# An audio tower on one core: every attention operation gets its own lag in samples, queries are packed two heads to a tile, and the normalisations move to ScalarE

## Chip, cores and metric

The kernel runs on one core of one Trainium2 chip. The metric is the device time of one execution in microseconds (us). The engines are named as the profile names them: PE (TensorE matmuls), PEld (its weight loads), DVE (VectorE), ACT (ScalarE), POOL (GpSimd) and SP (SyncE, which here only issues DMAs).

## What is computed

64 samples of 256 rows by 192 features go through three blocks: a tokenizer that pools windows of 4 rows (stride 2, so 127 tokens a sample), an attention with 12 heads, and a mixture of 8 experts plus one shared expert. Cut to what matters:

```python
# tokenizer
A = tanh(x @ W_w.T + W_b + b)                 # 256 x 192 a sample
scores = A @ V_w + V_b                        # one score a row
w = softmax(scores[idx], axis=-1)             # idx: 127 windows of 4 rows
attended = einsum('bpl,bplt->bpt', w, x[idx])
h = attended @ P_w.T + P_b                    # 127 x 192
# attention on layernorm(h)
latent = hidden @ basis_w.T                   # 127 x 64
scores = einsum('bnr,hrs,bms->bhnm', latent, head_mats, latent) / 8
probs = softmax(scores)                       # 12 heads, 127 x 127
ctx = probs @ v                               # 16 columns a head
h = h + ctx
# experts on layernorm(h): top 2 of 8, and a shared one
h = h + y + z
```

## The kernel before

Every engine has its own program, written out by hand, and the engines meet at semaphores. Two stages follow each other. In the first, tokenizer and attention run as a software pipeline over samples: `walk(step)` calls one `step(it)` per engine for it = 0 to 70, and in a step each engine works at operations of samples it, it-1, ... it-8. The order of an engine's program inside the step is fixed, and the same in every step; at the head and the tail of the walk the operations whose sample is outside 0 to 63 are left out. In the second stage, the experts run in groups of four samples (lines 1116 to 1123 on PE).

The operations of the first stage that the change touches, per sample:

- Tokens: PE multiplies into `tok_bank` (`token_layer`, L970), ACT writes tanh to `th` in SBUF (L501), DVE multiplies `th` with `v_tok_s` and sums to a score a row (`score_token`, L682), SP shifts the scores by one partition (L289), DVE takes the window's maximum, difference, sum, reciprocal and weights (L707 to L732) and ACT the exponential (L479); POOL multiplies the loaded frames `wins` with the weights and adds them up (L350, L356, L365).
- Normalisations: DVE takes mean and variance (L645, L650), POOL 1/sqrt (L330, L332), DVE writes `xn` = (res - mean) x rstd (`normed`, L657), ACT its f16 part (L441), POOL the remainder (L338).
- Attention: everything is split in a high and a low f16 part. A head's query has 64 rows; the head matrices `head_hi` and `head_lo` hold each head twice, so that `queries` (L922) gives 128 rows, the query twice. ACT copies them to `q_a` (L432), DVE writes the remainder to `q_b` (L668). `max_scores` (L938) computes scores a first time with one matmul per head, DVE takes the row maxima (L693), POOL splits them in two f16 parts (L377 to L385), PE transposes them, and SP puts them as two more rows into `q_b` (L281). `scores` (L953) then gives scores less their maximum, ACT takes the exponential to `probs` (L452), and `weighted` (L982) multiplies with the values. DVE divides by the sum (`att`, L764) and POOL adds to `res` (L370).

A group of 4 heads is called u (0 to 2); `q_bank`, `max_bank` and `s_bank` are one PSUM bank each, used three times a sample in turn. `lat_bank` and `turn_bank` are shared by several small operations. Most SBUF tiles have two buffers.

During the first eleven steps DVE and ACT also prepare weights (`make_heads`, `split_attn`, `measure`, `HI_SPLITS`, `LO_SPLITS`), and POOL runs a `partition_all_reduce` twice (L324 before the walk, L393 at the end of step 4).

Of the kernel before, what the change touches and what calls it, by code (L numbers as in the profile page):

```python
# [36 lines left out]
F16 = mybir.dt.float16  # L37
# [6 lines left out]
PL, STRIDE = 4, 2  # L44
# [6 lines left out]
UW = U * P  # L51
E, TOPK, G = 8, 2, 4
# [6 lines left out]
LAST = B + 7  # L59
KT = D // 2  # L60

# [9 lines left out]
def on(n):  # L71

    return not isinstance(n, int) or 0 <= n < B


def later(n, k):

    return not isinstance(n, int) or n >= k
# [7 lines left out]
def walk(step):  # L86

    for it in range(LAST):
        step(it, it % 2)
# [7 lines left out]
def audio_tower(nc, x, x_t, w_tok, b_tok, v_tok, vb_tok, p_tok, attn_w, attn_vb, core, head_res,  # L97
                gate_w, gate_b, w1, w3, w2, eye, out):
    with ExitStack() as ctx:
# [30 lines left out]
        head_hi = sb("head_hi", [128, NH, 128], F16)  # L130
        head_lo = sb("head_lo", [128, NH, 128], F16)
# [3 lines left out]
        head_raw = stage[:, 0:NH * 128].rearrange("p (h s) -> p h s", h=NH)  # L135
        core_raw = stage[:, NH * 128:NH * 128 + 128]
        b_tok_s = stage[:, NH * 128 + 256:NH * 128 + 256 + D]
        head_sum = stage[:, NH * 128 + 128:NH * 128 + 256]
# [12 lines left out]
        zero = sb("zero", [128, 1])  # L151
        unshift = sb("unshift", [128, 1])
# [4 lines left out]
        th = sb("th", [128, 2, 2 * D])  # L157
        score = sb("score", [128, 2, PL])
        win_max = sb("win_max", [P, 1])
        win_d = sb("win_d", [P, PL])  # L160
        win_e = sb("win_e", [P, PL])
        win_z = sb("win_z", [P, 1])
        win_r = sb("win_r", [P, 1])
        win_w = sb("win_w", [P, 2, PL])
# [5 lines left out]
        mv = sb("mv", [P, 2, 2])  # L170
        after_stats = sb("after_stats", [P, 4])
        rstd = sb("rstd", [P, 2, 1])
        vpe = sb("vpe", [P, 2, 1])
        xn = sb("xn", [P, 2, D])
# [5 lines left out]
        lat_a = sb("lat_a", [128, 2, P], F16)  # L180
        lat_b = sb("lat_b", [128, 2, P], F16)
        vals = sb("vals", [P, 2, NH, HV])
        q_a = sb("q_a", [128, 2, NH * P], F16)
        attn_raw = q_a[:].rearrange("p a n -> p (a n)").bitcast(F32)[:, 0:3 * AW].rearrange("p (a n) -> p a n", a=3)
        q_b = sb("q_b", [128, 2, NH * P], F16)
        row_max = sb("row_max", [P, 2, NH])
        neg_max = sb("neg_max", [P, NH])
        max_hl = sb("max_hl", [P, 2, 2 * NH], F16)
        max_hlT = sb("max_hlT", [2 * NH, 2, P], F16)
        probs = sb("probs", [P, 2, UW])  # L190
        ctxT = sb("ctxT", [128, 2, NU * P])
        recip = sb("recip", [P, NH])
        att = sb("att", [P, 2, D])
# [21 lines left out]
        for name, width in sizes:  # L215
# [18 lines left out]
            "xT_in0", "xT_in1", "wins_in0", "wins_in1", "max_rows_in", "shifted_in",  # L234
# [5 lines left out]
            "tanh_done", "win_exp", "pooledT_copied", "h_copied", "lat_hi", "q_hi",  # L240
            "exp_done", "ctxT_copied", "z2T_copied",

            "score_part", "score_done", "win_max_done", "win_d_done", "win_z_done", "win_r_done",
            "win_w_done", "stats1", "mv1", "xn1", "stats2", "mv2", "xn2", "z1T_copied", "lat_lo",
            "val_done", "q_lo", "max_done", "maxT_copied", "recip_done", "att_done", "logits_copied",

            "vpe1", "rstd1", "z1_hi", "z1_done", "vpe2", "rstd2", "z2_hi", "z2_done", "lat_b_done",
            "prod_done", "half_done", "pooled_done", "neg_done", "max_hi", "max_hl_done", "res_done",
# [9 lines left out]
        def _(sp):  # L258
# [9 lines left out]
            def step(it, par):  # L268

                n, w, a, j = it, it - 1, it - 1, it - 5  # L270
                if on(n):

                    if later(n, 2):
                        sp.wait_ge(s["tok_psum"], n - 1)
                    sp.dma_start(xT[0:KT, par, :, :],
                                 x_t[n, :, :].rearrange("(t p) q -> p t q", t=2)
                                 ).then_inc(s["xT_in1" if par else "xT_in0"], 16)
                if on(j):

                    sp.wait_ge(s["maxT_copied"], j + 1)  # L280
                    sp.dma_start(q_b[R:R + 2, 1 - par, :].rearrange("r (h n) -> r h n", h=NH),  # L281
                                 max_hlT[:, 1 - par, :]).then_inc(s["max_rows_in"], 16)
                if on(a):


                    if later(a, 1):
                        sp.wait_ge(s["win_max_done"], a)
                    sp.wait_ge(s["score_done"], a + 1)
                    sp.dma_start(score[0:P, 1 - par, 2:4], score[1:128, 1 - par, 0:2]).then_inc(s["shifted_in"], 16)  # L289
                if on(w):  # L290


                    if later(w, 2):
                        sp.wait_ge(s["half_done"], w - 1)
                    sp.dma_start(wins[:, 1 - par, :, :].rearrange("p l d -> p (l d)"),
                                 windows(x)[w, :, :]).then_inc(s["wins_in0" if par else "wins_in1"], 16)
# [17 lines left out]
        def _(pool):  # L314

            for m, (place, value) in enumerate((
                    (xT[KT:KT + 1, :, 1, :], 1.0), (pooled[:, :, D:D + 1], 1.0), (vals[:, :, :, HD:HV], 1.0),
                    (q_b[R:128, :, :], 0.0), (lat_b[R:128, :, :], 0.0), (lat_b[R:R + 2, :, :], SHIFT),
                    (eps[:], 1e-5), (minus_half[:], -0.5), (zero[:], 0.0), (unshift[:], -1.0 / SHIFT))):
# [7 lines left out]
            def norm_scale(n, k, mv_done, vpe_done, rstd_done):  # L327

                pool.wait_ge(mv_done, n + 1)
                pool.tensor_tensor(vpe[:, k, :], mv[:, k, 1:2], eps[0:P, :], ALU.add).then_inc(vpe_done, 1)  # L330
                pool.wait_ge(vpe_done, n + 1)
                pool.tensor_tensor(rstd[:, k, :], vpe[:, k, :], minus_half[0:P, :],  # L332
                                   ALU.pow).then_inc(rstd_done, 1)
# [855 lines left out]
```

## Time and profile before

| | |
|---|---|
| median of 3 runs | 1198.31 us (1196.72 to 1199.6) |
| the profiled execution, its own time | 1198.38 us |
| its span, first to last instruction | 1196.6 us |
| mean granted TensorE clock | 0.977 of full speed |
| busy share of PE, DVE, ACT, POOL | 88%, 80%, 55%, 52% |
| bytes moved by DMA | 52.26 MB |

The profile is of one execution, taken by the hardware profiler. Busy time of PE includes the pipeline of its matmuls, whose ends are modelled, so matmuls that follow each other overlap in it. Idle time in front of an instruction is put down to what released it last.

### The profile page before, as it was taken

To read this page: it belongs to the slowest core of one execution; us is meant where nothing else is said; L and a number is where in the kernel's file an instruction comes from. 1 tells how busy PE (TensorE), PEld (TensorE's weight loads), DVE (VectorE), ACT (ScalarE), POOL (GpSimd) and SP (SyncE) were. 2 spreads that over 40 slices of the span, in tenths; PEclk is the share of its full clock that TensorE was granted. 3 is DMA by queue.
4 is the path that set the end of the run, shared out by engine and by line. 5 is a ranking of instruction groups with operands and counts; after the bars stand their busy time and mean duration, and the time that the engine had idled before them with its cause. 6 is when DMAs were issued, how large, how long until landed. Compare 5 with 4: busy or idle time off the path is not lost.

```text
span 1196.6 us, 29756 instructions
## 1 busy us (share of the span) xinstructions
PE 1053.4 (88%) x9760; PEld 748.1 (63%) x9760; DVE 957.4 (80%) x2725; ACT 654.8 (55%) x1450; POOL 622.2 (52%) x1004
## 2 busy tenths in 40 slices
PE   1758889899999999999999868999999999999992
PEld 1636677777777777777777534566666666666661
DVE  5759999999999999999999829966666666666662
ACT  0247777777777777777777733344444444444440
POOL 2437776776767766777777533333333333333331
PEclk9979999999999999999999969999999999999996
DMA  6211212221222222122121000000000000000000
GB/s 214 95 40 42 62 62 62 62 62 62 62 62 65 73 68 63 61 63 62 62 62 55 17 1 0 1 6 17 17 13 14 16 17 17 15 13 16 17 17 16
DMA packets 42697, 52.26 MB, mean 44 GB/s; under 512 B 12544, under 2 KB 33760, under 8 KB 42336
## 3 DMA queue, kind: packets, MB, share of 16 engines
q1 hardware_dynamic: 42592, 50.92, 13.8%
q8 instruction: 58, 0.95, 0.3%
q14 instruction: 47, 0.39, 0.1%
HBM read 44.21 MB, written 6.24 MB: 42 GB/s over the span
## 4 chain that ended last, share of the span: by engine, by line
PE 51%; DVE 27%; issue 11%; ACT 5%; DMA 2%; POOL 1%; SPq 0%; DVEq 0%; POOLq 0%; ACTq 0%
PE lat_b_ L893 8%; DVE xn L657 7%; PE tok_b L893 6%; PE max_b L893 6%; PE pool_b L893 6%; PE turn_b L893 6%; PE q_bank L893 5%; PE s_bank L893 5%; DVE row_max L693 4%; DVE q_b L668 4%; ACT q_a L432 3%; PE ctx_b L893 3%; PE turn_b L995 3%; PE ctx_b L983 2%; DVE res L810 1%
## 5 line engine op out<-in xcount | busy, mean ns | idle before, releaser
L412 POOL TENSOR_TENSOR q_b<-q_b,q_a 128x508 f16<-128x508 f32 x144 | 165.7, 1150 | 301.2 <-ACT q_a L541 301.2
L541 ACT ACTIVATE q_a<-q_b 128x508 f16<-128x508 f32 x144 | 90.2, 627 | 194.4 <-DVE q_b L798 192.8
L893 PE MATMUL max_b<-lat_a,q_a 128*127 128x127 f16 x768 | 81.3, 230 | 64.2 <-ACT q_a L432 63.5
L693 DVE TENSOR_REDUCE row_max<-max_b 127x4 f32<-127x508 f32 x192 | 130.2, 678 | 7.5 <-PE max_b L893 7.4
L452 ACT ACTIVATE probs<-s_bank,exp_scale 127x508 f32<-127x508 f32 x192 | 129.6, 675 | 5.6 <-PE s_bank L893 5.4
L668 DVE TENSOR_TENSOR q_b<-q_bank,q_a 64x508 f16<-64x508 f32 x192 | 128.2, 668 | 2.6 <-ACT q_a L432 2.6
L893 PE MATMUL tok_b<-w_tok_s,xT 96*128 96x192 f32 (+1 forms) x512 | 115.5, 352 | 15.7 <-DMA xT<-in_x_t 15.7
L893 PEld LDWEIGHTS max_b<-lat_a,q_a 128*127 128x127 f16 x768 | 68.8, 140 | 96.6 <-ACT q_a L432 94.7
L432 ACT ACTIVATE q_a<-q_bank 128x508 f16<-128x508 f32 x192 | 112.6, 587 | 4.3 <-PE q_bank L893 3.9
L657 DVE TENSOR_SCALAR xn<-res,mv,rstd 127x192 f32<-127x192 f32 x128 | 102.3, 799 | 14.3 <-POOL rstd L332 14.2
L893 PE MATMUL q_bank<-lat_a,head_hi 128*128 128x127 f16 x768 | 109.5, 223 | 1.2 <-DVE q_b L668 0.5
L893 PE MATMUL q_bank<-lat_a,head_lo 128*128 128x127 f16 x768 | 108.5, 222 | 0.0
L338 POOL TENSOR_TENSOR z<-xn,z 127x192 f16<-127x192 f32 x128 | 77.1, 602 | 58.6 <-ACT z L441 58.6
L350 POOL TENSOR_TENSOR wins<-wins,win_w 127x768 f32<-127x768 f32 x64 | 93.9, 1467 | 9.1 <-issue 6.9
L893 PEld LDWEIGHTS tok_b<-w_tok_s,xT 96*128 96x128 f32 (+1 forms) x512 | 85.3, 200 | 16.1 <-issue 13.8
L441 ACT ACTIVATE z<-xn 127x192 f16<-127x192 f32 x128 | 46.4, 363 | 85.3 <-DVE xn L657 85.1
L798 DVE SCALAR_TENSOR_TENSOR q_b<-turn_b,inner_scale,q_a 128x508 f32<-128x508 f32 x72 | 53.8, 747 | 48.8 <-PE turn_b L893 48.3
L798 DVE SCALAR_TENSOR_TENSOR q_b<-lat_b_,inner_scale,q_a 128x508 f32<-128x508 f32 x72 | 53.8, 747 | 48.8 <-PE lat_b_ L893 48.5
L682 DVE CUSTOM_DVE_ANT_0 th<-th,v_tok_s,vb_s 128x192 f32<-128x192 f32 x128 | 84.2, 658 | 0.1
L893 PEld LDWEIGHTS q_bank<-lat_a,head_hi 128*128 128x128 f16 x768 | 73.4, 98 | 12.0 <-issue 10.1
L893 PE MATMUL s_bank<-q_a,lat_a 128*127 128x508 f16 x192 | 76.8, 400 | 1.9 <-DMA q_b<-max_hlT 0.6
L893 PEld LDWEIGHTS q_bank<-lat_a,head_lo 128*128 128x128 f16 x768 | 76.1, 99 | 0.0
(178 smaller groups left out, 3071.2 us busy)
## 6 DMA issues: line engine op xcount, KB each, us to landing
wins<-in_x SPq DMA_DIRECT2D x64, 384.0 KB, 3.7
xT<-in_x_t SPq DMA_DIRECT2D x64, 192.0 KB, 3.4
out<-res SPq DMA_DIRECT2D x16, 381.0 KB
z2T<-in_w SPq DMA_DIRECT2D x2, 1728.0 KB, 9.2
score<-score SPq DMA_DIRECT2D x64, 1.0 KB
q_b<-max_hlT SPq DMA_DIRECT2D x64, 6.0 KB
z2T<-in_w SPq DMA_DIRECT2D x1, 864.0 KB, 5.4
stage<-in_head_res SPq DMA_DIRECT2D x1, 768.0 KB, 4.8
```

The lines of the kernel that those rows point to most:

```text
L338: pool.tensor_tensor(z[:, par, D:2 * D], xn[:, k, :], z[:, par, 0:D], ALU.subtract).then_inc(lo_done, 1)
L350: pool.tensor_tensor(wins[0:P, par, :, :], wins[0:P, par, :, :], win_w[:, par, :].unsqueeze(2).to_broadcast([P, PL, D]), ALU.mult).then_in ...
L412: pool.tensor_tensor(inner_lo[:, half_, :], inner[:, half_, :], inner_hi[:, half_, :], ALU.subtract).then_inc(s["inner_lo_done"], 1)
L432: act.activation(q_a[:, side, u * UW:(u + 1) * UW], q_bank[:, 0:UW], ACT.Copy).then_inc(s["q_hi"], 1)
L452: act.activation(probs[:, (side + u) % 2, :], s_bank[0:P, 0:UW], ACT.Exp, scale=exp_scale[0:P, :]).then_inc(s["exp_done"], 1)
L541: act.activation(inner_hi[:, half_, :], inner[:, half_, :], ACT.Copy).then_inc(s["inner_hi_done"], 1)
L657: dve.tensor_scalar(xn[:, k, :], res[:, n, :], mv[:, k, 0:1], rstd[:, k, :], ALU.subtract, ALU.mult).then_inc(xn_done, 1)
L668: dve.tensor_tensor(q_b[0:R, side, u * UW:(u + 1) * UW], q_bank[0:R, 0:UW], q_a[0:R, side, u * UW:(u + 1) * UW], ALU.subtract).then_inc(s[ ...
L682: dve.tensor_tensor_reduce(out=th[:, side, cols], in0=th[:, side, cols], in1=v_tok_s[:], scale=1.0, scalar=vb_s[:, 0:1], op0=ALU.mult, op1 ...
L693: dve.tensor_reduce(row_max[:, side, u * U:(u + 1) * U], max_bank[0:P, 0:UW].rearrange("p (h m) -> p h m", h=U), AX.X, ALU.max).then_inc(s ...
L798: dve.scalar_tensor_tensor(inner[:, half_, :], banks[2 + half_][:, 0:GW], inner_scale[:], silu[:, half_, :], ALU.mult, ALU.mult).then_inc( ...
L893: return pe.matmul(out_, lhsT, rhs, start=start, stop=stop)
```

## The change

The walk over steps and the one fixed order per engine are kept, but every operation gets a lag of its own, so that the walk has 79 steps (`LAST = B + 15`) in place of 71. Seven things are done together:

1. **Lags.** The order in each engine's step is a new list (shown below for three engines), and a sample takes up to 15 steps to pass.
2. **Packed queries.** `head_hi` and `head_lo` hold six pairs of two heads in place of twelve heads held twice. A query matmul now gives two different heads in 128 rows, so a group u needs 4 matmuls in place of 8, and the copies of ACT and DVE are 128x254 in place of 128x508 and 64x508. `max_scores` uses `lat_d`, the latent set twice on the diagonal of a 128x254 tile, with 2 matmuls of 254 columns in place of 4 of 127. `scores` still wants each query's two copies in `q_a` and its remainder in `q_b`: SP now makes them with six DMAs a sample from SBUF to SBUF, and one more for `lat_b`.
3. **Three buffers** (`RING`) for `lat_a`, `lat_b`, `q_a` and `q_b`. To make room, `probs` and `ctxT` lie in the tile `stage`.
4. **Unnormalised frame weights.** POOL multiplies the frames with `win_e`, the exponential itself; its sum goes as the bias column through the projection, and ACT divides while it copies `res` out of PSUM (`copy_h`). DVE's difference and weights are gone.
5. **Normalisations on ScalarE.** ACT computes res x rstd + shift with both as operands a partition; POOL computes the shift, and the 1/sqrt of two samples in one instruction.
6. **tanh in PSUM**: ACT writes it back to `tok_bank`, and DVE's score reads it there.
7. The row maxima are split on DVE in place of POOL, and the attention's sum is added by DVE out of PSUM in place of POOL (`residual`).

```diff
-LAST = B + 7
+LAST = B + 15
+LAG = 4
+RING = 3
...
-        head_raw = stage[:, 0:NH * 128].rearrange("p (h s) -> p h s", h=NH)
+        head_raw = stage[:, 0:NH * R].rearrange("p (h s) -> p h s", h=NH)
...
+            def spread_hi(n):
+
+                if on(n):
+                    sp.wait_ge(s["q_hi"], NU * (n + 1))
+                    for r in (0, R):
+                        for c in (0, 1):
+                            sp.dma_start(q_a[r:r + R, n % RING, c * QW:(c + 1) * QW],
+                                         q_pair[c * R:(c + 1) * R, n % 2, :]).then_inc(s[f"spread{n % RING}"], 16)
+
+            def spread_lo(n):
+
+                if on(n):
+                    sp.wait_ge(s["q_lo"], NU * (n + 1))
+                    for c in (0, 1):
+                        sp.dma_start(q_b[0:R, n % RING, c * QW:(c + 1) * QW],
+                                     q_lows[c * R:(c + 1) * R, n % 2, :]).then_inc(s[f"spread{n % RING}"], 16)
...
-                pool.tensor_tensor(rstd[:, k, :], vpe[:, k, :], minus_half[0:P, :],
-                                   ALU.pow).then_inc(rstd_done, 1)
...
+                    pool.tensor_tensor(rstd[:, n % 2, :], vpe[:], minus_half[0:P, :].to_broadcast([P, 2]),
+                                       ALU.pow).then_inc(s["rstd_done"], 1)
...
+                    act.activation(tok_bank[:, 0:2 * D], tok_bank[:, 0:2 * D], ACT.Tanh).then_inc(s["tanh_done"], 1)
...
+                    act.activation(xn1[:, n % 2, :], res[:, n, :], ACT.Identity, bias=shift[:, n % 2, 0:1],
+                                   scale=rstd[:, n % 2, 0:1]).then_inc(s["xn1"], 1)
...
-                dve.tensor_scalar(xn[:, k, :], res[:, n, :], mv[:, k, 0:1], rstd[:, k, :],
-                                  ALU.subtract, ALU.mult).then_inc(xn_done, 1)
...
+                    dve.tensor_tensor(q_lows[:, n % 2, cols], q_bank[:, 0:2 * P], q_pair[:, n % 2, cols],
+                                      ALU.subtract).then_inc(s["q_lo"], 1)
...
-                    for h in range(U):
-                        o = q_bank[:, h * P:(h + 1) * P]
-                        mm(o, head_hi[:, u * U + h, :], lat_a[:, side, :], stop=False)
-                        last = mm(o, head_lo[:, u * U + h, :], lat_a[:, side, :], start=False)
...
+                    for k in range(2):
+                        o = q_bank[:, k * P:(k + 1) * P]
+                        mm(o, head_hi[:, 2 * u + k, :], lat_a[:, n % RING, :], stop=False)
+                        last = mm(o, head_lo[:, 2 * u + k, :], lat_a[:, n % RING, :], start=False)
...
+                        pe.wait_ge(s[f"max_rows{n % RING}"], 16 * turn)
+                        pe.wait_ge(s[f"lat_b{n % RING}"], 16 * turn)
+                        pe.wait_ge(s[f"spread{n % RING}"], 16 * 6 * turn)
```

The three waits at the end stand in front of `scores(0, n)`.

The order on three engines, in the middle of the walk. SP before, a little over one step (`wins` are the frames, `xT` the tokens, `max_hlT` the rows of maxima):

```order
L295 DMA wins<-in_x 128x768
L275 DMA xT<-in_x_t 96x2x256
L281 DMA q_b<-max_hlT 2x12x127
L289 DMA score<-score 127x2
L295 DMA wins<-in_x 128x768
```

SP now, one step and the first transfer of the next:

```order
L275 DMA xT<-in_x_t 96x2x256
L305 DMA q_a<-q_pair 64x762 x4
L313 DMA q_b<-q_lows 64x762 x2
L284 DMA wins<-in_x 128x768
L320 DMA q_b<-max_hlT 2x12x127
L297 DMA lat_b<-lat_a 64x127
L291 DMA score<-score 127x2
L275 DMA xT<-in_x_t 96x2x256
```

Four transfers a step have become eleven, and the rows of maxima stand behind the frames. DVE before, the stretch from the attention's division to the window's difference:

```order
L758 RECIPROCAL recip<-turn_b 127x12
L764 TENSOR_TENSOR att<-turn_b,recip 127x192
L693 TENSOR_REDUCE row_max<-max_b 127x4
L644 MEMSET after_stats 127x1
L645 BN_STATS stats<-res 127x6
L649 MEMSET after_stats 127x1
L650 BN_AGGR mv<-stats 127x2
L693 TENSOR_REDUCE row_max<-max_b 127x4
L668 TENSOR_TENSOR q_b<-q_bank,q_a 64x508
L702 TENSOR_TENSOR lat_a<-lat_b_,lat_a 64x127
L707 TENSOR_REDUCE win_max<-score 127x1
L657 TENSOR_SCALAR xn<-res,mv,rstd 127x192
```

DVE now, from the same division on:

```order
L891 RECIPROCAL recip<-turn_b 127x12
L897 TENSOR_TENSOR turn_b<-turn_b,recip 127x12x16
L834 BN_AGGR mv<-stats 127x2
L906 TENSOR_TENSOR res<-turn_b,res 127x192
L800 TENSOR_REDUCE win_top<-score 127x1
L914 BN_STATS stats<-res 127x6
L859 TENSOR_TENSOR q_lows<-q_bank,q_pair 128x254
L922 BN_AGGR mv<-stats 127x2
L866 TENSOR_REDUCE row_max<-max_b 127x2x2
L840 TENSOR_TENSOR lat_a<-lat_b_,lat_d 64x127
L876 TENSOR_SCALAR max_hl<-row_max 127x12
L883 SCALAR_TENSOR_TENSOR max_hl<-row_max,max_hl 127x12
```

`xn` has left DVE, the two halves of `max_hl` and the addition to `res` have come, and operations that need each other stand apart, with one of another sample between them. ACT now, the first part of a step (`stage` holds `probs`; the two `res` operands are the normalisations):

```order
L574 ACTIVATE q_pair<-q_bank 128x254
L620 ACTIVATE z2<-res,shift,rstd 127x192
L611 ACTIVATE xn2<-res,shift,rstd 127x192
L554 ACTIVATE lat_d<-lat_b_ 64x127
L594 ACTIVATE stage<-s_bank,exp_scale 127x508
L559 ACTIVATE lat_d<-lat_b_ 64x127
L566 ACTIVATE lat_a<-lat_b_ 64x127
L500 ACTIVATE tok_b<-tok_b 128x384
L526 ACTIVATE res<-pool_b,win_r 127x192
```

Before, ACT had no normalisation with operands a partition: it copied the finished `xn` to `z`, twice a step. The copies of the latent (`lat_d` twice) and of `res` out of `pool_b` have changed or come with them.

## Rows read from the trace of the kernel before

**Rows 1.** The page: busy time of each engine, share, instructions.

```profile
PE 1053.4 (88%) x9760; PEld 748.1 (63%) x9760; DVE 957.4 (80%) x2725; ACT 654.8 (55%) x1450; POOL 622.2 (52%) x1004
```

**Rows 2.** Windows: busy us of PE, PEld, DVE, ACT, POOL; clock; DMA share; GB/s.

```profile
300.00:400.00 100.00, 91.34 (x1067) 72.64 (x1066) 95.48 (x311) 72.81 (x186) 70.37 (x135) 1.00 0.23 67
```

**Rows 3.** Timeline of SP, one step: start, us on its queue, transfer.

```profile
405.75 0.62 SPq L289 DMA_DIRECT2D score<-score  x1
406.41 0.80 SPq L295 DMA_DIRECT2D wins<-in_x  x1
407.25 0.42 SPq L275 DMA_DIRECT2D xT<-in_x_t  x1
410.20 0.68 SPq L281 DMA_DIRECT2D q_b<-max_hlT  x1
415.46 0.62 SPq L289 DMA_DIRECT2D score<-score  x1
```

**Rows 4.** Tiles over the whole span: ns min/median/max, first and last start.

```profile
L657 DVE TENSOR_SCALAR xn<-res,mv,rstd x128: 360/378/1611, 36.7 to 702.9; 127x192 f32<-127x192 f32 x128
L682 DVE CUSTOM_DVE_ANT_0 th<-th,v_tok_s,vb_s x128: 399/654/1335, 20.9 to 657.9; 128x192 f32<-128x192 f32 x128
L295 SPq DMA_DIRECT2D wins<-in_x x64: 342/788/3437, 22.7 to 659.3; - x64
```

**Rows 5.** Groups by line and shape, 200 to 600 us (41 steps): busy, mean ns.

```profile
L693 DVE TENSOR_REDUCE row_max<-max_b 127x4 f32<-127x508 f32 x123 | 83.5, 678 | 1.6 <-PE max_b L893 1.6
L452 ACT ACTIVATE probs<-s_bank,exp_scale 127x508 f32<-127x508 f32 x123 | 83.0, 675 | 0.0
L668 DVE TENSOR_TENSOR q_b<-q_bank,q_a 64x508 f16<-64x508 f32 x124 | 82.8, 667 | 0.0
L432 ACT ACTIVATE q_a<-q_bank 128x508 f16<-128x508 f32 x123 | 72.3, 587 | 0.0
...
L657 DVE TENSOR_SCALAR xn<-res,mv,rstd 127x192 f32<-127x192 f32 x82 | 65.7, 802 | 0.0
...
L332 POOL TENSOR_TENSOR rstd<-vpe,minus_half 127x1 f32<-127x1 f32 x82 | 44.9, 548 | 6.4
...
L441 ACT ACTIVATE z<-xn 127x192 f16<-127x192 f32 x82 | 29.7, 363 | 43.7 <-DVE xn L657 43.7
...
L461 ACT ACTIVATE pooledT<-pool_b 128x254 f32<-128x254 f32 x41 | 15.7, 382 | 9.1 <-PE pool_b L1021 9.1
...
L764 DVE TENSOR_TENSOR att<-turn_b,recip 127x192 f32<-127x192 f32 x41 | 14.6, 357 | 1.4
...
L732 DVE TENSOR_SCALAR win_w<-win_e,win_r 127x4 f32<-127x4 f32 x41 | 9.4, 229 | 1.4
```

**Rows 6.** The chain that ended last, some of PE's pieces: start, us.

```profile
405.34 0.45 PE q_bank L893 x8
405.79 0.43 PE s_bank L893 x2
406.22 0.34 PE ctx_b L983 x8
```

**Rows 7.** DMA issues: transfer, count, KB each, us from issue to landing.

```profile
wins<-in_x SPq DMA_DIRECT2D x64, 384.0 KB, 3.7
```

**Rows 8.** Timeline of DVE: the last weight measure before the second all-reduce.

```profile
43.42 1.94 DVE L582 TENSOR_REDUCE amax<-z2T 128x1 f32<-128x1728 f32 x1
```

**Rows 9.** The chain that ended last, in the start-up and at the experts' start.

```profile
12.85 2.76 DVE stage L587
...
21.84 2.44 DMA score<-score
...
56.10 0.21 POOL max_hl L385
...
69.53 0.18 POOL vpe L330
...
706.45 2.28 PE tok_b L893 x5
```

More of the change, by code:

```diff
@@ L51 @@
 UW = U * P
+NP = NH // 2
+QW = NP * P
 E, TOPK, G = 8, 2, 4
@@ L266, in _, with load_tokens @@
             sp.dma_start(core_raw, core).then_inc(s["head_params"], 16)
[L268 to L270 removed]
+            def load_tokens(n):
                 if on(n):
[L273 removed]
+                    if n >= 2:
                         sp.wait_ge(s["tok_psum"], n - 1)
[L275 removed]
+                    sp.dma_start(xT[0:KT, n % 2, :, :],
                                  x_t[n, :, :].rearrange("(t p) q -> p t q", t=2)
[L277 to L296, printed above, removed]
@@ L423, in _, with tanh @@
         def _(act):
-            def step(it, par):
-                n1, n2, n3, n4, n5, n6, n7, n8 = (it - back for back in range(1, 9))
-                odd = 1 - par
-                def query_hi(u, n, side):
-                    if not on(n):
-                        return
+            def tanh(n):
+                if on(n):
+                    act.wait_ge(s["tok_psum"], n + 1)
+                    act.activation(tok_bank[:, 0:2 * D], tok_bank[:, 0:2 * D], ACT.Tanh).then_inc(s["tanh_done"], 1)
@@ L906, in norm_transposes, with token_layer @@
                 return last
-            def step(it, par):
-                n1, n2, n3, n4, n5, n6, n7, n8 = (it - back for back in range(1, 9))
-                odd = 1 - par
-                def queries(u, n, side):
-                    if not on(n):
-                        return
-                    if u == 0 and is_number(n, 0):
+            def token_layer(c, n):
+                if on(n):
+                    if c == 0:
+                        if n == 0:
+                            pe.wait_ge(s["consts"], 10)
+                            pe.wait_ge(s["tok_ready"], 1)
+                        pe.wait_ge(s[f"xT_in{n % 2}"], 16 * (n // 2 + 1))
+                        if n >= 1:
+                            pe.wait_ge(s["score_done"], n)
+                    for tile, k in enumerate((KT, KT + 1)):
+                        last = mm(tok_bank[:, c * D:(c + 1) * D], xT[0:k, n % 2, tile, c * 128:(c + 1) * 128],
+                                  w_tok_s[0:k, tile, :], start=(tile == 0), stop=(tile == 1))
+                    if c == 1:
+                        last.then_inc(s["tok_psum"], 1)
@@ L917, in queries @@
+            def queries(u, n):
+                if on(n):
+                    if u == 0 and n == 0:
                         pe.wait_ge(s["heads_ready"], 1)
@@ L934, in max_scores, with weighted @@
+            def weighted(u, n):
+                if on(n):
+                    pe.wait_ge(s["exp_done"], NU * n + u + 1)
                     if u == 0:
                         pe.wait_ge(s["val_done"], n + 1)
-                    else:
-                        pe.wait_ge(s["max_done"], NU * n + u)
-                    for h in range(U):
-                        c = (u * U + h) * P
-                        last = mm(max_bank[0:P, h * P:(h + 1) * P], q_a[:, side, c:c + P], lat_a[:, side, :])
-                    last.then_inc(s["max_psum"], 1)
```

855 lines of the change are left out of this document (492 added, 363 removed).

## Prediction

> **What bounds the kernel now.** I read the page first, then windows by stage, then the chain of waits, then groups and single tiles. The page's shares hide two stages: PE is busy 88% of the span and DVE 80% [rows 1]. The experts begin at 706.45 us [rows 9] and end with the span at 1196.6: 490.2 us that the change doesn't touch. With the 1.8 us that lie outside the span (1198.38 less 1196.6) that is 492.0 us as before. Everything else is the walk over samples.
>
> In its steady part a step takes 9.70 us: SP issues the shift of the scores at 405.75 and again at 415.46, always in the same place of a step [rows 3]. A window of 100 us there has PE busy 91.34, DVE 95.48, ACT 72.81 and POOL 70.37 us at a granted clock of 1.00 [rows 2]; times 9.70/100 that is PE 8.86, DVE 9.26, ACT 7.06 and POOL 6.83 us a step. So DVE sets the step, and PE is close behind. One DVE operation stands out: `xn` takes 378 ns in the median and 1611 at most [rows 4], 802 in the mean [rows 5], for always the same 127x192. The long ones lie beside POOL's multiplication of the frames. `z` waits for `xn` for 43.7 us in 41 steps [rows 5].
>
> **DVE after.** Out go: two `xn` of .80 [rows 5], 1.60 us; the difference and the weights of a window, .23 each by the `win_w` row [rows 5], .46; four small memsets, which I leave uncounted. The three query remainders shrink from 64x508 (.667) to 128x254. Between `att` (192 columns, .357) and .667 (508) [rows 5] 254 columns cost .357 + 62/316 x .310 = .42, so 3 x .25 = .75 go. In come the two parts of the maxima, .23 each (again the `win_w` row), .46, and the addition to `res`, 192 columns, .36. Net -1.99: 9.26 becomes 7.27. The score out of PSUM can cost its minimum now or its median (.40 to .65, [rows 4]); I count no gain. If POOL holds up the small new operations as it holds `xn`, they lie in the chain of the maxima and could cost some .7 more: 8.0 at the top. DVE then no longer sets the step.
>
> **ACT after.** It has 7.06. Three copies of queries fall from .587 to .382 (a 128x254 row is `pooledT`) [rows 5]: -.62. Two copies `z` of .363 give way to three normalisations with two operands a partition. No row shows two. One operand makes .675 of .587 at 508 columns [rows 5], so .09 each, and .363 + .18 = .54 is my price. From below it is .363 (operands free), from above .675 (no 192 columns should cost more than 508 with one). So 3 x .54 - .73 = +.89, between +.36 and +1.30. Two more latent copies of 64x127 cost at most a `z` each; at .26 they add .52 (from below nothing, from above .73). Sum 7.06 - .62 + .89 + .52 = 7.85, at most 8.47. That is near, but copies of one form now stand back to back, where they overlap.
>
> ACT buys DVE's relief here: +.89 there for -1.60 on DVE. Left on DVE, the normalisations would make it 7.27 + 1.60 = 8.87, and it would bound again. The Trainium skill, "ScalarE: Activation LUTs", section "Rules for kernel authors", tells authors to put additions and multiplications on VectorE and not on ScalarE. In the free case the trace agrees (378 ns on DVE against my .54), in the mean beside POOL it does not (802). By the rule the move would be a loss, by the rows a gain of 1.60 - .89 = .7 a step in the sum of both engines.
>
> **PE after.** Queries take eight matmuls in .45 us, three times a step [rows 6]; four take half: -.68. The other matmuls have as many columns as before (the packed maxima 2 x 254 in place of 4 x 127). 8.86 - .68 = 8.18. Busy time of PE counts the modelled ends too; summed up without them (pieces as queries .45, scores .43, weighted .34 [rows 6]) a step needs some 7.5 to 7.9. With the share of 95% that the bounding engine now reaches, that is 7.9 to 8.3. I take 8.18: PE becomes the bound.
>
> **POOL after.** It loses the splitting of maxima, the addition to `res` and one of two calls of the power, and gains a cast and two shifts. The power of two elements costs between .548 (one element [rows 5]) and twice that, so nothing is added at the worst: at most 6.83, and no bound.
>
> **SP after.** Score .62, frames .80, tokens .42 and rows of maxima .68 make 2.52, with .04 between transfers (406.37 to 406.41 [rows 3]): for eleven .44. The seven new ones cost s each, and no row has their form (64 rows, SBUF to SBUF): .42 from below, .80 from above. I take .62, the other SBUF-to-SBUF row of about one partition width. 2.96 + 7 x .62 = 7.3; .42 gives 5.9, .80 gives 8.56, which would be the bound. The rows of maxima now stand behind the frames, which land after 3.7 us [rows 7] where a shift of scores needs 2.44 [rows 9]. They are split a whole step ahead of the scores, and three buffers of `q_b` let the next sample's spreads start early, so I cost the wait at nothing; without that cover it would be up to 3.7 - 2.4 = 1.3 a step.
>
> **Head and tail.** The head matrices are half as large, so `stage` at 2.76 us [rows 9] halves (1.4), and so do two more passes over the same tile, the two halves' splits and a load; I put all of it at 6.6 us, an estimate with 1.4 as its one sure part. Today POOL's second all-reduce is queued behind the maxima of sample 0 (56.10), and POOL resumes at 69.53, 13.2 us later [rows 9], while the last weight measure had ended at 45.36 [rows 8]. Now no maximum is on POOL: 45.4 - 6.6 + 13.2 = 52. Then four steps that are still part-filled, some 21 us, 56 full steps T, and 14 steps of draining. The drain now lasts 47.8 us (the last shift was issued at 658.62, the experts begin at 706.45), for seven steps; the longer tail has thinner steps, and I put it at 62, between 50 and 80. So the time is 52 + 21 + 62 + 492 + 56 T = **627 + 56 T**. T = 8.18 gives 627 + 458 = **1085**.
>
> **Rivals.**
> PE bound, the forecast: T from 7.8 to 8.5, 1064 to 1103. Chance .54.
> Better: PE's pieces follow without gaps and the tail is short. T = 7.5, 1047. For it speak pieces of 7.5; against it that no engine now passes 95%. Chance .13.
> SP bound: the spreads cost what the frames cost, s = .80. T = 8.6, 1109. For it, the frames' median .788; against it, .42 for the tokens [rows 3], which are from DRAM as the frames are. Chance .15.
> ACT bound: both upper prices hold, 8.47, and ACT reaches 95% as DVE does: T = 8.87, 1124. For it, the chain already runs through `z` and `q_a`; against it, back-to-back copies. This is where the page's rule on ScalarE would lead if a normalisation costs .675 there. Chance .10.
> Slower than before: SP's queue grows, since a spread can cost far more than any median. The time of before is reached at T = (1198.4 - 627)/56 = 10.2, that is 2.96 + 7 s = 10.2, s = 1.03. The frames took 3437 ns once [rows 4], which speaks for it; medians of .42 to .79 against it. s = 1.1 gives T = 10.7 and 1226. Chance .05.
> No change: the lags add so much head and tail, or the step keeps its 9.7 for a reason that I haven't seen (a shared bank, a turn of a buffer): T = 10.2 with the same sum. Against it, that the two engines above 9 both get less work. Chance .03.
>
> **How the numbers follow.** A measurement of this kernel can tell .2% from no change (1196.72 to 1199.6 over three). Faster than that are the first four cases, .92; the same .03; slower .05. The range leaves out the last two and the far side of the best: 1046 to 1126.
>
> **What would show it.** In the middle of the walk the shift of the scores every 8.2 us; PE over 95% busy, DVE near 88%, ACT near 90%. SP's spreads at .6 each. No row over .6 us among normalisations on ACT; the new maxima on DVE at .23. POOL resuming near 52, and the experts near 593 (1085 - 492 = 593). Wrong would be: spreads at .8 or more with SP's queue full, ACT over 95%, or PE waiting a good part of a step for `spread` or `max_rows`.

## The result and the profile after

The changed kernel takes 1095.51 us (median; 1094.62 to 1096.53), against 1197.51 before in the same comparison: ratio 0.9148, 95% interval 0.913 to 0.9166. The forecast was 1085, with 1046 to 1126 as its range.

The page's row of busy time, and the window from 200 to 500 us (columns as in [rows 2]):

```profile
PE 999.4 (91%) x8608; PEld 701.7 (64%) x8608; DVE 796.2 (73%) x2405; ACT 670.2 (61%) x1578; POOL 552.1 (50%) x820
```

```profile
200.00:500.00 300.00, 297.41 (x3132) 234.81 (x3133) 248.64 (x923) 268.99 (x740) 212.46 (x368) 1.00 0.57 150
```

PE is busy 99% of the window, DVE 83%, ACT 90%, POOL 71%. Before, DVE led with 95% [rows 2]. The bound has passed from DVE to PE. The step is read from SP's queue again, here its timeline of one step (start, us on the queue, transfer):

```profile
406.33 0.63 SPq L291 DMA_DIRECT2D score<-score  x1
407.00 0.79 SPq L275 DMA_DIRECT2D xT<-in_x_t  x1
408.78 2.39 SPq L305 DMA_DIRECT2D q_a<-q_pair  x4
411.22 1.25 SPq L313 DMA_DIRECT2D q_b<-q_lows  x2
412.51 0.59 SPq L284 DMA_DIRECT2D wins<-in_x  x1
413.14 0.69 SPq L320 DMA_DIRECT2D q_b<-max_hlT  x1
413.88 0.49 SPq L297 DMA_DIRECT2D lat_b<-lat_a  x1
414.41 0.63 SPq L291 DMA_DIRECT2D score<-score  x1
```

The shift of the scores comes at 406.33 and 414.41. From sample 12 (120.36) to sample 63 (534.94) that is 8.13 us a step in place of 9.74. SP has its eleven transfers on hand for 6.8 us of it, and waits about one us in front of the spreads, which cost .60 each. Its waits from 200 to 550 us (us in total, times, longest us):

```profile
SPq L305 <- ACT q_pair L574: 35.2, 39, 1.9
```

Groups by line and shape from 200 to 550 us (columns as in [rows 5]):

```profile
L859 DVE TENSOR_TENSOR q_lows<-q_bank,q_pair 128x254 f16<-128x254 f32 x131 | 54.5, 416 | 7.4 <-ACT q_pair L574 6.5
L574 ACT ACTIVATE q_pair<-q_bank 128x254 f16<-128x254 f32 x131 | 48.8, 373 | 1.0
L790 DVE CUSTOM_DVE_ANT_0 dot<-tok_b,v_tok_s,vb_s 128x192 f32<-128x192 f32 x83 | 33.9, 408 | 1.3
L410 POOL TENSOR_TENSOR rstd<-vpe,minus_half 127x2 f32<-127x2 f32 x43 | 30.9, 718 | 3.8 <-POOL vpe L398 0.6
L620 ACT ACTIVATE z<-res,shift,rstd 127x192 f16<-127x192 f32 x43 | 23.6, 548 | 0.0
L611 ACT ACTIVATE xn<-res,shift,rstd 127x192 f32<-127x192 f32 x43 | 23.4, 543 | 0.0
L883 DVE SCALAR_TENSOR_TENSOR max_hl<-row_max,max_hl 127x12 f16<-127x12 f32 x43 | 8.7, 203 | 1.5
L876 DVE TENSOR_SCALAR max_hl<-row_max 127x12 f16<-127x12 f32 x43 | 7.5, 175 | 1.3
```

Some of PE's waits in the same stretch (us in total, times, longest). A weight load (PEld) that waits holds up the matmul (PE) behind it, so where both rows name the same place they show one standstill and aren't added (in a run below both start at 407.01, after waits of 1.44 and 1.25 us):

```profile
PEld s_bank L1075 <- ACT stage L594: 8.7, 37, 0.8
...
PEld s_bank L1075 <- DMA q_b<-max_hlT: 3.3, 5, 0.8
PE s_bank L1075 <- DMA q_b<-max_hlT: 2.3, 4, 0.6
```

The only DMA that PE waits for is the rows of maxima: 3.3 us in 350 by its weight loads, 2.3 by its matmuls.

### The profile page after: what moved, and what is told of

It reads as the page before. It is cut to its first block, busy times and chain, and to the rows that moved or that the text cites. A ratio compares the mean times of both kernels' runs of the same rounds, so it can differ in the third digit from the quotient of the medians.

```text
span 1093.6 us, 28349 instructions
## 1 busy us (share of the span) xinstructions
PE 999.4 (91%) x8608; PEld 701.7 (64%) x8608; DVE 796.2 (73%) x2405; ACT 670.2 (61%) x1578; POOL 552.1 (50%) x820
## 4 chain that ended last, share of the span: by engine, by line
PE 77%; DVE 7%; SPq 4%; DMA 4%; issue 4%; ACT 3%; POOL 1%; ACTq 0%; DVEq 0%; POOLq 0%
PE tok_b L1075 14%; PE s_bank L1075 10%; PE pool_b L1075 9%; PE max_b L1075 8%; PE lat_b_ L1075 8%; PE turn_b L1075 7%; PE q_bank L1075 6%; PE ctx_b L1222 5%; PE ctx_b L1075 3%; SPq L305 2%; PE pool_b L1120 2%; DMA q_b<-max_hlT 2%; DVE res L992 2%; PE turn_b L1233 2%; DMA xT<-in_x_t 1%
## 5 line engine op out<-in xcount | busy, mean ns | idle before, releaser
L1075 PE MATMUL tok_b<-w_tok_s,xT 96*128 96x192 f32 (+1 forms) x512 | 121.2, 364 | 29.2 <-DMA xT<-in_x_t 25.9
L594 ACT ACTIVATE stage<-s_bank,exp_scale 127x508 f32<-127x508 f32 x192 | 129.8, 676 | 6.7 <-PE s_bank L1075 5.4
L366 POOL TENSOR_TENSOR wins<-wins,win_e 127x768 f32<-127x768 f32 x64 | 94.0, 1468 | 11.0 <-issue 10.2
L859 DVE TENSOR_TENSOR q_lows<-q_bank,q_pair 128x254 f16<-128x254 f32 x192 | 79.9, 416 | 11.6 <-ACT q_pair L574 9.1
L1222 PE MATMUL ctx_b<-stage,vals 127*17 127x127 f32 x1536 | 79.5, 277 | 0.5 <-ACT stage L594 0.5
L672 ACT ACTIVATE q_a<-tok_b,power 128x508 f32<-128x508 f32 x72 | 49.2, 683 | 44.1 <-PE tok_b L1075 44.1
L574 ACT ACTIVATE q_pair<-q_bank 128x254 f16<-128x254 f32 x192 | 71.8, 374 | 5.5 <-PE q_bank L1075 3.6
L1075 PE MATMUL max_b<-lat_d,q_pair 128*127 128x254 f16 x384 | 73.9, 274 | 1.2 <-ACT q_pair L574 0.6
L1075 PE MATMUL s_bank<-q_b,lat_b 128*127 128x508 f16 x192 | 72.7, 379 | 0.0
L672 ACT ACTIVATE q_a<-pool_b,power 128x508 f32<-128x508 f32 x72 | 49.2, 684 | 38.2 <-PE pool_b L1075 38.2
L376 POOL TENSOR_TENSOR half<-wins 127x384 f32<-127x384 f32 x64 | 66.7, 1043 | 8.3 <-issue 7.7
```

Of the source, the lines that this page charges most:

```text
L366: pool.tensor_tensor(wins[0:P, n % 2, :, :], wins[0:P, n % 2, :, :], win_e[:, n % 2, :].unsqueeze(2).to_broadcast([P, PL, D]), ALU.mult).t ...
L574: act.activation(q_pair[:, n % 2, u * 2 * P:(u + 1) * 2 * P], q_bank[:, 0:2 * P], ACT.Copy).then_inc(s["q_hi"], 1)
L594: act.activation(probs[:, (n + u) % 2, :], s_bank[0:P, 0:UW], ACT.Exp, scale=exp_scale[0:P, :]).then_inc(s["exp_done"], 1)
L672: act.activation(silu[:, half_, :], banks[half_][:, 0:TB * P], ACT.Silu, scale=power[:, W1:W1 + 1]).then_inc(s["silu_done"], 1)
L859: dve.tensor_tensor(q_lows[:, n % 2, cols], q_bank[:, 0:2 * P], q_pair[:, n % 2, cols], ALU.subtract).then_inc(s["q_lo"], 1)
L1075: return pe.matmul(out_, lhsT, rhs, start=start, stop=stop)
```

## Experiments

The kernel before ran beside each group of runs (1197.65 to 1198.97); all times below are medians, and the changed kernel's is 1095.5.

**Query matmuls twice.** In `queries`:

```diff
-                    for k in range(2):
+                    for k in (0, 1, 0, 1):
```

> The changed kernel with every query matmul done twice into the same place (the result is the same; PE gets 4 matmuls more, three times a step). Theory PE: PE is the bound, busy 98.7 to 100% of the middle of the walk, step 8.13 us. Four query matmuls take .22 to .23 us, so a step gets .68 longer: 8.8, and the run 56 to 64 x .68 = 38 to 44 us longer, 1134 to 1139 us. Theory queue: what sets the step is the loop over SP (copy of the queries on ACT, six spreads, rows of maxima, scores), which stands in the chain of waits; then PE has some room and the run gets less than 15 us longer.

Measured: 1127.52 (1127.07 to 1128.22), +32. The window from 200 to 500 us:

```profile
200.00:500.00 300.00, 300.00 (x3345) 245.09 (x3346) 232.50 (x864) 259.67 (x693) 199.07 (x347) 1.00 0.54 140
```

PE has no idle time left; the step is 8.67. PE's busy time a step goes from 8.13 x .991 = 8.06 to 8.67, by .61, and .07 of it fills what stood idle. PE sets the step, as forecast; the size falls short of the forecast (1134 to 1139), since the matmuls cost .61 a step and not .68. The .54 by which the step grew, times 57 steps, gives 31 of the 32.

**Two more DMAs on SP.** A tile `spare` takes them:

```diff
+                    for c in range(2):
+                        sp.dma_start(spare[:, n % RING, c, :],
+                                     q_lows[0:R, n % 2, 64 * c:64 * c + 64]).then_inc(s[f"spread{n % RING}"], 16)
```

> The changed kernel with two small DMAs more per step on SP (64 rows of 128 bytes into a tile that nobody reads), behind the spreads. SP's transfers of a step take 6.84 us and some .3 between them, 7.1 of 8.13. With two more at .6 it is 8.4. Theory SP as second bound: the step becomes 8.4 to 8.5, run 1110 to 1118 us. Rival: SP's own wait for the queries is part of a loop, so that every us on the queue is already paid: step 9.4, run 1165. Third: the queue has more room than its row times say, no change.

Measured: 1148.88 (1147.2 to 1150.19), +53, a step of 9.03. PE's waits, 200 to 550 us:

```profile
PEld s_bank L1085 <- DMA q_b<-max_hlT: 29.2, 32, 1.7
PE s_bank L1085 <- DMA q_b<-max_hlT: 22.8, 26, 1.5
```

By the weight loads that is 29.2 us of waiting for the rows of maxima, against 3.3 in the changed kernel. SP itself now hardly waits for the queries any more, where it waited 35.2 us in the changed kernel:

```profile
SPq L306 <- ACT q_pair L584: 2.8, 7, 0.6
```

So the queue is full, and that is the theory of the second bound. Added up over its timeline from 200 to 550 us, SP's transfers take 324 of 350 us, and the gaps of .04 between them some 20 more. The theory's size was short because it added up usual rows, 8.4 a step; some last much longer (15 of 508 over 1 us, the longest 1.95; why isn't shown), and their mean adds up to 8.9. The step lost .9, not .3 and not the full 1.3. None of the three expectations met the size.

**Rows of maxima ahead of the frames.**

```diff
-                load_frames(it - 1)
                 spread_max(it - 8)
+                load_frames(it - 1)
```

> The changed kernel with SP issuing the rows of maxima ahead of the frames in place of behind them. In the middle of the walk PE waits for those rows 5.6 us in 350 (1.6%), and they land 2.90 us after their issue in the chain. Theory: the rows come .65 us earlier and these waits go: step 8.13 becomes 8.05 to 8.1, run 2 to 6 us faster, 1090 to 1093. Rival: the waits only move to another place, or the frames then come late for POOL: no change or slower.

Measured: 1089.64 (1088.32 to 1094.52), -6, a step of 8.06. PE is busy 299.65 of 300 us there, and its waits for the rows are gone from the list (the 5.6 us in the expectation adds two rows of one standstill; it was 2.3 to 3.3):

```profile
200.00:500.00 300.00, 299.65 (x3161) 236.91 (x3160) 248.93 (x934) 270.76 (x745) 213.95 (x371) 1.00 0.57 151
```

The prediction had costed the place behind the frames at nothing; it cost these 6 us. One of the four executions took 1094.52, so the size is rough; the same edit gains 4.8 in a second pair of runs further down (1085.94 to 1081.14).

**Normalisations back on DVE.** `first_norm` and `second_norm` are one `tensor_scalar` each on DVE, `z2` is copied from `xn2` on ACT, and POOL's two shifts are gone:

```diff
+                    dve.tensor_scalar(xn1[:, n % 2, :], res[:, n, :], mv[:, n % 2, 0, 0:1], rstd[:, n % 2, 0:1],
+                                      ALU.subtract, ALU.mult).then_inc(s["xn1"], 1)
...
+                second_norm(it - 12)
                 attention_recip(it - 10)
...
                 query_lo(0, it - 7)
+                first_norm(it - 6)
```

> The changed kernel with the two normalisations back on DVE (one tensor_scalar each, as before the change), ACT copying z2 from xn2; the shifts of POOL are gone. DVE is busy 83% of 8.13 us, 6.75 a step. Theory of the prediction: beside POOL's work a normalisation costs DVE .80 as before, 6.75 + 1.60 = 8.35, DVE is the bound again: step 8.6 to 8.8, run 1122 to 1135 us. Rival: with the free price of .38 DVE has 7.5 us, ACT loses 1.3, PE stays the bound, and the run stays within 3 us of 1095.5 or gets a little faster, so that moving them to ACT bought nothing here.

Measured: 1142.73 (1141.65 to 1143.68), +47, a step of 8.99. The groups:

```profile
L846 DVE TENSOR_SCALAR xn<-res,mv,rstd 127x192 f32<-127x192 f32 x39 | 35.0, 896 | 0.0
L896 DVE SCALAR_TENSOR_TENSOR max_hl<-row_max,max_hl 127x12 f16<-127x12 f32 x39 | 23.0, 589 | 1.3
L837 DVE TENSOR_SCALAR xn<-res,mv,rstd 127x192 f32<-127x192 f32 x39 | 14.5, 371 | 0.0
```

and PE's waits:

```profile
PEld lat_b_ L1169 <- issue: 20.5, 38, 0.5
PEld max_b L1088 <- DVE row_max L879: 9.6, 39, 0.3
...
PE lat_b_ L1169 <- DVE max_hl L896: 15.0, 38, 0.4
```

DVE is busy only 88% of the window, PE 94%. The direction is that of the theory, the reason isn't: DVE did not become full. By its weight loads PE stands .53 us a step in front of the transpose of the maxima (the third row is the same standstill) and .25 in front of the values, for a row maximum: .78 of the .86 us by which the step has grown. The transpose waits for the second half of the maxima, which stands behind a normalisation of 896 ns and itself takes 589 ns in place of 203.

Both long rows end within .12 us of an operation of POOL. In the changed kernel a shift stood on POOL between the power and the addition into `pooled` (L417), and another in front of the addition into `half` (L424). They are gone here, and each addition comes right behind what stood in front of the shift: the normalisation falls beside `half` in 42 of 45 steps (200 to 600 us), the second half of the maxima beside `pooled` in all 39 (200 to 550 us; in the changed kernel in 4 of 43). So this run changes POOL's order too, and not DVE's work alone.

**The second normalisation beside the first, in the middle of DVE's step.**

```diff
-                second_norm(it - 12)
                 attention_recip(it - 10)
...
                 query_lo(0, it - 7)
+                second_norm(it - 11)
                 first_norm(it - 6)
```

> The normalisations on DVE again, but the second one stands beside the first in the middle of DVE's step and not at its start. In the run with both on DVE the first took 371 ns and the second, at the start of the step, 868, and it stood in the chain from the row maxima to the latent, the halves of the maxima and PE's transpose; DVE was busy 88%, PE 94%. Theory place: DVE has room for 2 x .37, what cost 47 us was the place; the second now costs .37 to .5 and the run comes back to 1095 to 1105 us. Theory load: any .8 to 1.2 us more on DVE delay the maxima, wherever they stand, and the run stays above 1125.

Measured: 1110.6 (1109.68 to 1111.52), +15. Both normalisations now take .37, but the small operation is still held up; from the groups and PE's waits:

```profile
L896 DVE SCALAR_TENSOR_TENSOR max_hl<-row_max,max_hl 127x12 f16<-127x12 f32 x42 | 23.7, 563 | 1.4
```

```profile
PEld lat_b_ L1169 <- issue: 13.6, 40, 0.4
...
PE lat_b_ L1169 <- DVE max_hl L896: 7.4, 36, 0.3
```

The timelines of POOL and of DVE at one such place:

```profile
403.61 0.59 POOL L385 TENSOR_TENSOR pooled<-half 127x192 f32<-127x192 f32 x1
```

```profile
403.62 0.60 DVE L896 SCALAR_TENSOR_TENSOR max_hl<-row_max,max_hl 127x12 f16<-127x12 f32 x1
```

The operation begins with POOL's addition and ends with it, in 40 of 42 steps; in the changed kernel POOL's shift comes first, and the operation is through in .17, ahead of the addition. Place explains 32 of the 47 us. The remaining 15 show at the transpose: PE's weight loads wait there .32 us a step (13.6 in 42 steps) where the step has grown by .25, and the hold-up of the small operation (.39) covers it. It needn't be DVE's load that costs them: with the addition later on POOL they might go. That rival wasn't run.

**That, with the rows of maxima ahead of the frames** (the edits of both runs together).

> Both normalisations in the middle of DVE's step, as in the run that gave 1110.6, and the rows of maxima ahead of the frames on SP. With the normalisations at .37 each the chain no longer ran through DVE but through SP's queue: the copy of the queries, six spreads, the frames, 3.02 us for the rows of maxima, the scores. Theory: what is left of the loss, 15 us, is this loop. Rows that come .6 us earlier in a loop of two steps give some .3 a step, 56 x .3 = 17: 1093 to 1099 us, against 1089.6 for the same order with the normalisations on ACT. Rival: DVE itself (90% busy) delays PE in each step, and the order on SP buys no more than the 6 us that it bought before: 1103 to 1107.

Measured: 1113.53 (1110.85 to 1114.25). Theory and rival both fail: the order on SP buys nothing here. PE's waits show why:

```profile
PEld lat_b_ L1169 <- issue: 16.5, 42, 0.5
```

No wait for the rows of maxima is left; PE's weight loads wait .39 us a step at the transpose, for DVE's `max_hl`, which takes 591 ns in the mean, beside POOL's addition in all 42 steps. The chain of SP that I had read in one step of the run before was not the one that set its time.

**The kernel before with only the normalisations on ACT.**

```diff
+                    act.activation(xn[:, k, :], res[:, n, :], ACT.Identity, bias=shift[:, k, :],
+                                   scale=rstd[:, k, :]).then_inc(xn_done, 1)
...
-                dve.tensor_scalar(xn[:, k, :], res[:, n, :], mv[:, k, 0:1], rstd[:, k, :],
-                                  ALU.subtract, ALU.mult).then_inc(xn_done, 1)
```

> The kernel before with only the normalisations moved: ACT writes xn (res x rstd + shift) where DVE did, then copies z as before; POOL computes the shift. DVE loses 1.60 us a step (9.26 becomes 7.66), PE keeps 8.86, ACT gets 1.08 (8.1). Theory engines: the step was set by DVE's work, so it falls to what PE needs, 9.0 to 9.2, and the run to 1158 to 1170 us. Theory lags: without lags of its own for every operation the chain inside a step (variance, power, shift, normalisation, copy, remainder, transposes) sets the time, one engine waits for the next, and the step stays at 9.5 or more, the run above 1185 us; it may even be slower than before, since POOL's shift and ACT's second pass lengthen that chain.

Measured: 1218.15 (1217.29 to 1220.06), ratio 1.0167 (1.0151 to 1.0184): slower than before, a step of 10.07. DVE falls to 79% and PE to 89% busy. The chain of a step:

```profile
406.94 0.45 ACT xn L446
407.38 0.02 issue
407.41 0.37 ACT z L452
407.78 0.07 issue
407.85 0.37 POOL z L344
408.22 0.14 issue
408.36 0.22 POOL vpe L331
408.58 0.07 issue
408.65 0.55 POOL rstd L335
...
409.52 1.47 POOL wins L356
```

POOL is busy 74%, yet it stands in the ring: its fixed order puts the frames behind a remainder that waits for ACT in the same step. Relief of the fullest engine gave nothing in the old order. This agrees with the theory of lags, in its stronger form. The lags alone, without the other parts, weren't run.

**tanh into SBUF.**

```diff
-                    act.activation(tok_bank[:, 0:2 * D], tok_bank[:, 0:2 * D], ACT.Tanh)
+                    act.activation(th[:, n % 2, :], tok_bank[:, 0:2 * D], ACT.Tanh)
```

> The changed kernel with tanh written to SBUF and the score read there, as before the change (PE's next tokens then wait for the tanh and not for the score). In PSUM the score takes .408, in SBUF it took .65 in the median. Theory: DVE gets .5 us a step more (83 to 89%), and as with the normalisations each delay of DVE reaches PE through the maxima: 3 to 15 us slower, 1098 to 1111. Rival: PE is the bound and DVE has room: within 2 us, or faster because the bank is free earlier.

Measured: 1094.57 (1092.73 to 1096.32): no difference. The score reads SBUF in .435 in the mean, not in the .65 of before. Before, 81 of 83 scores (200 to 600 us) take over .6 us, and all of these begin beside POOL's work on the frames; in this run only 4 of 82 do, so the new order keeps them apart. This part of the change brought nothing that can be measured.

**Maxima over partitions on PE.** POOL's two `partition_all_reduce` go; PE transposes, DVE takes the maximum, PE spreads it. The splits and scales that need the maxima (`split_attn`, `scale_ffn`) move from the end of DVE's step to its start:

```diff
+                pe.transpose(q_bank[0:w, 256:384], amax[:, c0:c1], eye_s[:]).then_inc(s["amax_T"], 1)
+                pe.wait_ge(s["diag"], k + 1)
+                mm(q_bank[:, 384:384 + w], ones[0:w, :], diag[0:w, 0:w]).then_inc(s["amax_B"], 1)
...
+                link(dve.tensor_reduce(tops[0:w, :], q_bank[0:w, 256:384], AX.X, ALU.max))
+                dve.tensor_scalar(diag[0:w, 0:w], eye_s[0:w, 0:w], tops[0:w, :], None, ALU.mult).then_inc(s["diag"], 1)
```

> The changed kernel without POOL's two partition_all_reduce: PE transposes the maxima, DVE takes their maximum and PE spreads it over the partitions with a matmul by ones (the same values). In the changed kernel POOL does nothing between 39.05 and 53.45 but the reduction itself (.39), and the granted clock is .50 in the stretch behind it. Theory: that pause is paid in full and the clock falls because of it, so the run gets 12 to 16 us faster, 1080 to 1084. Rival: the tokens land late as well (8 us behind the experts' weights) and DVE prepares weights, so other things of the start-up take the place of the pause: less than 5 us, above 1090.

Measured: 1085.94 (1085.08 to 1086.76), -9.6, between the two. The shift of sample 4 comes 10.7 us earlier (44.09 for 54.83), but the next four steps take 31.0 us as against 29.9, though the granted clock reads 1.00 in all of them (.77 in the changed kernel).

**And the experts' weights later, in parts.**

```diff
-W1_MAX, W3_MAX, W2_MAX, FFN_MAX, FFN_SCALES = 1, 2, 3, 4, 5
+W1_MAX, W3_MAX, W2_MAX, FFN_MAX, FFN_SCALES = 5, 8, 10, 10, 11
...
+HI_SPLITS = {12: ("w2",), 14: (("w1", 0),), 16: (("w1", 1),), 18: (("w1", 2),), 20: (("w3", 0),),
+             22: (("w3", 1),), 24: (("w3", 2),)}
+LO_SPLITS = {13: "w2", 15: ("w1", 0), 17: ("w1", 1), 21: ("w3", 0), 23: ("w3", 1)}
```

> As the run before in this list, and the experts' weights are loaded in seven parts in steps 2 to 8 in place of three in steps 0 to 2, measured and scaled by step 11, and split one piece every second step from 12 to 24 in place of all in steps 6 to 11. Theory: the start-up's other delays are the tokens that land behind those loads (8.0 us in the chain) and the splits on ACT and DVE in steps 6 to 11; ACT (89% busy) and DVE (83%) have room for them later, so it is another 8 to 12 us faster, 1070 to 1075. Rival: the later splits of 1 to 1.5 us each stretch the full steps, where ACT and the loop over SP have little room, and give back what the start-up wins: within 3 us of the run before.

Measured: 1099.96 (1094.81 to 1106.88), 14 slower than the run without it. The rival holds, and more: the shift of sample 8 comes 4 us earlier (71.11 for 75.08), and each remainder then stands whole in the chain of a full step, behind a row maximum:

```profile
130.10 0.69 DVE row_max L866
130.79 2.00 DVE w_lo L780
```

DVE was idle 20% of the time from 120 to 220 us, but not at that place.

**Rows ahead and maxima on PE together.**

> Rows of maxima ahead of the frames, and the maxima over partitions on PE in place of POOL. The two alone gave 1089.6 and 1085.9 against 1095.5. Theory: one acts in every full step and the other in the start-up, so they add: 1095.5 - 5.9 - 9.6 = 1080, between 1078 and 1082. Rival: they share something (PE's clock behind the pause): above 1084.

Measured: 1081.14 (1079.29 to 1083.3), ratio 0.9025 (0.9008 to 0.9041): they add, and this version beats both kernels.

**That, with the splits earlier** (`HI_SPLITS` in steps 5 to 9, `LO_SPLITS` in 5 to 7).

> As the run before, with the splits of the experts' weights in steps 5 to 9 on ACT and 5 to 7 on DVE, in place of 6 to 11 and 7 to 11. In the start-up DVE and ACT are busy 4 and 3 us of 10, and in steps 9 to 11 each remainder of 1.5 us stands in the chain behind a row maximum. Theory: the remainders leave the chain, 3 to 7 us faster than the run before, 1073 to 1077. Rival: earlier they hold up the first samples as much, no difference, or slower by the ACT pieces of 1.1 us that stand together.

Measured: 1081.16 (1080.26 to 1082.27): no difference, the rival. The shift of sample 8 comes 5.8 us later (80.07 for 74.31) and that of sample 12 only 2.6 (110.85 for 108.28): most of what the splits cost at first they save later.

## Why the prediction was right, point by point

**The step.** PE as the bound at 8.18: measured 8.13 in the middle, 8.185 from sample 8 to 63; the run that doubles the query matmuls shows that they are paid for (.54 of their .61 a step). PE lost .80 a step (8.86 to 8.06), of which the packed queries, by that run, are .61 and not .68; where the other .2 comes from no run shows. Of the engines, PE has 8.06 (8.18 forecast), DVE 248.64/300 x 8.13 = 6.74 (7.27), ACT 7.29 (7.85), POOL 5.76 (at most 6.83). DVE is lower since the score took its minimum, .41, for which I had counted no gain (.52 of the .53). On ACT two errors nearly cancel: I counted two more latent copies where there is one (three of .26 to .27 for two, so .26 too much), and left out that the copy of `res`, which now divides, and the exponential each grow by .09. The rest is overlap: ACT's rows add up to 8.80 a step in place of 8.14, but its busy time to 7.29 in place of 7.06.

**Normalisations.** Price .54, measured .543 and .548. My reason for the gain was half right. On DVE they don't fill the engine: its share was 88 to 90%. The maxima come late, and PE waits for them. The Trainium skill, "ScalarE: Activation LUTs", section "Rules for kernel authors", would keep them on VectorE; single prices agree with it (.37 there, .54 on ACT), the kernel's time doesn't (+15 and +47 us). The other hold-up is told by the Trainium skill, "GPSIMD Engine Reference", section "Specifications": POOL shares its SBUF interfaces with DVE, with contention for DVE instructions with two SBUF inputs or in a 2-port mode. The traces agree for POOL's addition: the same 127x12 operation with two SBUF inputs takes 171 ns in the run with the rows ahead (order on DVE as in the changed kernel) and 563 to 591 where it falls beside the addition. They don't for every operation of POOL: in that run it took 170 and 173 ns in two steps in which POOL's power (127x2) lasted all through it. I had named this price (up to .7 a step) and not what decides over it: the moment at which it stands, which POOL's order sets as much as DVE's. So the 15 and 47 us are what the normalisations cost on DVE with POOL's order as it was in those runs; what they cost there at the best isn't shown.

**SP.** Spread .60 forecast at .62; sum 7.1 for 7.3. The sum was right, and the queue is no bound in the changed kernel. Two transfers more, 1.25 us a step, fill it and cost 53 us, since some rows then last far longer than usual. The wait for the rows of maxima, which I put at nothing, cost 6 us.

**Head and tail: where the 10.4 us lie.** The sum counted from POOL's restart, so I take its marks on POOL, at the addition into `half`. It is POOL's first operation in these early steps; later two short ones, .8 us together, come first. Lines of POOL's timeline:

```profile
37.59 1.47 POOL L366 TENSOR_TENSOR wins<-wins,win_e 127x768 f32<-127x768 f32 x1 [0.80 <-ACT win_e L509]
45.35 0.39 POOL L465 PARTITION_ALL_REDUCE amax_all<-amax  x1 [6.30 <-issue]
53.45 0.98 POOL L376 TENSOR_TENSOR half<-wins 127x384 f32<-127x384 f32 x1 [7.71 <-issue]
...
76.25 1.99 POOL L376 TENSOR_TENSOR half<-wins 127x384 f32<-127x384 f32 x1
...
536.82 1.01 POOL L376 TENSOR_TENSOR half<-wins 127x384 f32<-127x384 f32 x1
```

POOL resumes at 53.45 (forecast 52). The four part-filled steps take 22.8 us, to 76.25 (21). The 56 full steps take 460.6, to 536.82 (458), and the drain 66.2, to the experts at 603.03 (62). The experts take 490.6 (490.2), and 1.9 lie outside the span (1.8). So every term is a little short and none by much: 1.4, 1.8, 2.5, 4.2, .4 and .1 make the 10.4 us over the forecast, the drain the most.

Marked by SP's shift of the scores the same time looks otherwise: 29.9 us from sample 4 (54.83) to sample 8 (84.75), where 21 were forecast, then 450.2 to sample 63 and 68.1 to the experts. The shift stands 1.4 us behind that addition of its step at sample 4, 8.5 behind it at sample 8 and 6.1 to 6.7 in full steps, so a part of these 29.9 us is the pipeline filling up between the two marks. In that stretch stand these pieces of the chain that ended last:

```profile
59.14 1.65 PE tok_b L1075 x4
...
62.48 1.39 PE tok_b L1075 x4
...
74.62 2.97 DMA q_b<-max_hlT
```

Four token matmuls take 1.65 and 1.39 where they take .71 to .85 in full steps. From 50 to 60 us the granted clock is .50 (the level of 1.2 GHz), after a pause: PE was busy 1.5 us of these ten and 4.3 of the ten before. Yet the clock doesn't explain these pieces: in the run with the maxima on PE it reads 1.00 from 30 to 80 us, and pieces of 1.65 and 1.39 stand in its chain all the same. Why they are long there isn't shown. Then the first pass over SP, up to the rows of maxima, stands in the chain (70.20 to 77.59).

**Not tested.** The unnormalised weights, the packing itself and the three buffers weren't undone one by one, nor were the lags run alone. What each of them is worth of the 102 us isn't shown.

## What to carry to other kernels

When several engines are 80 to 95% busy, their busy sums give a floor. The rest is in the order: who waits for whom, at which place of a step. Work on an engine with idle time is free only at the place where that idle time lies, and taking a small operation off a second engine can move its next one beside yours. Two rows of a profile can show one standstill (a weight load that waits and the matmul behind it); compare what you add up with the growth of the step. Add up a queue by the mean of its rows, not by the usual one, before you call it free. Before you call a part of the pipeline longer than forecast, mark its start and its end on the engine from which you counted. The part-filled steps at the start aren't shorter in proportion to their work: without the pause four of them took 31.0 us (7.7 a step against 8.1), with PE busy 81% and DVE 62%. A relief for the fullest engine may be worth nothing, or less, until the order around it lets the others use it.

## What the runs showed of the hardware

The `partition_all_reduce` whose own row is .39 us kept POOL from other work for 14.4 us (from 39.06 to 53.45), 7.7 of it behind the row; without the two the run is 9.6 us shorter. A DVE operation with two SBUF inputs (127x12, 171 ns alone) that starts beside POOL's 127x192 addition ends with it, after .59 us, in 40 of 42 steps of one run; in the few steps where POOL's power of 127x2 lasted all through it, it took 170 to 173 ns.
